# Projections with three slots of normalised x and of its transpose, and another order of work in a batch

## The diff under test

`xn` and `xnT` get a third slot each: the third of `xn` is `v_st`, which is idle in this stage, and the third of `xnT` is a tensor that lies where `xgT` and `hidT` of the next stage lie. `pos_b` and the semaphores of the scatters have three slots as well. Within a turn VectorE normalises batch `f + 1` first and then takes the statistics of `f + 2`, TensorE transposes `f + 1` right after the values of `f`, and ScalarE copies it there. The load of x comes earlier on its queue. An expert's three matrices are issued one by one between the high parts instead of together. In the last turn the ranks and the table come before the query and key pieces. The products, the transposes and the splits are the same ones as before.

```diff
--- before.py
+++ after.py
@@ -160,7 +160,7 @@
         row_of = sb("row_of", [P, TT, E])
         chosen = sb("chosen", [P, 2, TT, E])
         pos_f = sb("pos_f", [P, TT, 2])
-        pos_b = sb("pos_b", [P, 2, TT, 2], I32)
+        pos_b = sb("pos_b", [P, 3, TT, 2], I32)
         wsum = sb("wsum", [P, TT])
         wrec = sb("wrec", [P, TT])
         pos_all = sb("pos_all", [P, B * TT, 2])
@@ -216,7 +216,11 @@
         th, hg, hid = tiles_at(4 * C, 2, C), tiles_at(6 * C, 2, C), tiles_at(8 * C, 2, C)
         yt = tiles_at(10 * C, 2, C)
 
+        with nc.sbuf_tensor("xnT_third", [P, CC, T], F32) as xnT_third:
+            pass
         xgT, hidT = (sb(n, [P, 2, 2, C], F32R) for n in ("xgT", "hidT"))
+        xn_slots = [xn[:, 0, :, :], xn[:, 1, :, :], v_st[:, :, :]]
+        xnT_slots = [xnT[:, 0, :, :], xnT[:, 1, :, :], xnT_third[:, :, :]]
 
         ident, tri, ones = (consts[:, c:c + P] for c in (C_ID, C_TRI, C_ONE))
         iota_e = consts[:, C_IOTA:C_IOTA + TT * E].rearrange("p (t e) -> p t e", t=TT)
@@ -254,7 +258,7 @@
         logits_done, route_chain, route_ready = sems("logits_done", "route_chain", "route_ready")
         rk_full, row_done, rank_chain, egap_done, pos_ready = sems("rk_full", "row_done", "rank_chain", "egap_done", "pos_ready")
         ct_full = sem("ct_full")
-        scattered = sems("scattered0", "scattered1")
+        scattered = sems("scattered0", "scattered1", "scattered2")
         tab_chain, tab_ready, tab_out, tab_in, rows_ready = sems("tab_chain", "tab_ready", "tab_out", "tab_in", "rows_ready")
         halves_set, zeroed, pad_out, spare_out = sems("halves_set", "zeroed", "pad_out", "spare_out")
         xg_in = [sem(f"xg_in{s}") for s in range(4)]
@@ -320,8 +324,12 @@
         def expert_weights(eng, e):
             wait_if(eng, wlo_done, e)
             settle(eng)
-            for src, dst in ((wg, staged_gu[:, :, 0:C]), (wu, staged_gu[:, :, C:2 * C]), (wd, staged_d)):
-                eng.dma_start(dst, src[e:e + 1, :, :].rearrange("e (k p) n -> p (e k) n", p=P)).then_inc(staged_in, 16)
+            for n in range(3):
+                expert_matrix(eng, e, n)
+
+        def expert_matrix(eng, e, n):
+            src, dst = ((wg, staged_gu[:, :, 0:C]), (wu, staged_gu[:, :, C:2 * C]), (wd, staged_d))[n]
+            eng.dma_start(dst, src[e:e + 1, :, :].rearrange("e (k p) n -> p (e k) n", p=P)).then_inc(staged_in, 16)
 
         def zero_pads(eng, experts):
 
@@ -420,6 +428,10 @@
                 if f in (2, 3):
                     qk_landed(1)
                     load_stack(0, 0, range(4 * (f - 2), 4 * (f - 2) + 4))
+                if more == 3:
+                    sp.wait_ge(ln_done, TT * f + 2 * TT)
+                    settle(sp)
+                    load_x(f + 3, 1 - s)
                 if has_back(f):
                     store_qk(f - 1, 0)
                     store_qk(f - 1, 1)
@@ -427,11 +439,6 @@
                     zero_pads(sp, range(E // 2))
                 if has_back(f):
                     store_qk(f - 1, 2)
-                if more == 3:
-                    sp.wait_ge(ln_done, TT * f + 2 * TT)
-                    settle(sp)
-                    load_x(f + 3, 1 - s)
-                if has_back(f):
                     store_qk(f - 1, 3)
 
             projections(sp, project, lambda a, s: None)
@@ -439,8 +446,8 @@
 
             sp.wait_ge(tab_in, 16)
             sp.wait_ge(spare_out, 16 * SPARE_TILES)
-            for s in range(2):
-                sp.wait_ge(scattered[s], 16 * 2 * TT * (B // 2))
+            for s in range(3):
+                sp.wait_ge(scattered[s], 16 * 2 * TT * len(range(s, B, 3)))
             sp.wait_ge(pad_out, 16 * E)
             xg_t = xg_scr.rearrange("(n p) c -> n p c", p=P)
 
@@ -563,7 +570,7 @@
                 for k in range(CC):
                     wait_if(pe, xnT_done, 2 * a - 1 + k)
                     for t in range(TT):
-                        last = pe.transpose(a_xt_ps[:, k, P * t:P * t + P], xn[:, s, t, P * k:P * k + P], ident)
+                        last = pe.transpose(a_xt_ps[:, k, P * t:P * t + P], xn_slots[a % 3][:, t, P * k:P * k + P], ident)
                     last.then_inc(axt_full, 1)
 
             def ranks(a):
@@ -579,7 +586,7 @@
                 for t in range(TT):
                     wait_if(pe, v_copied, TT * f + (t - 1))
                     for k in range(CC):
-                        last = pe.matmul(v_ps[:, t % 2, 0:VR], xnT[:, s, k, P * t:P * t + P], wvr_s[:, k, :],
+                        last = pe.matmul(v_ps[:, t % 2, 0:VR], xnT_slots[f % 3][:, k, P * t:P * t + P], wvr_s[:, k, :],
                                          start=(k == 0), stop=(k == CC - 1))
                     last.then_inc(v_full, 1)
 
@@ -587,13 +594,14 @@
                 w, t = (wq_s, wk_s)[m % 2], m // 2
                 wait_if(pe, lo_done, 4 * a + (m - 1))
                 for k in range(CC):
-                    last = pe.matmul(p_ps[:, m % 2, :], w[:, k, P * t:P * t + P], xnT[:, s, k, :], start=(k == 0), stop=(k == CC - 1))
+                    last = pe.matmul(p_ps[:, m % 2, :], w[:, k, P * t:P * t + P], xnT_slots[a % 3][:, k, :], start=(k == 0), stop=(k == CC - 1))
                 last.then_inc(qk_full, 1)
 
             def first_scores(k):
 
                 if k == 0:
                     pe.wait_ge(stack_in[0], 16 * STACK_DMAS)
+                pe.wait_ge(xnT_done, 2 * min(B, FIRST + k // 2 + 2))
                 wait_if(pe, max_done, k)
                 j, t = k // TT, k % TT
                 for r in range(2):
@@ -604,28 +612,29 @@
 
             def project(f, s, more):
                 values_and_logits(f, s)
+                if more:
+                    if f > FIRST:
+                        pe.wait_ge(max_done, 2 * (f - FIRST))
+                    transpose_x(f + 1, 1 - s)
+                if more == 0:
+                    ranks(f)
+
+                    pe.matmul(ct_ps[:, 0:E], ones, seen[:, :], start=True, stop=True).then_inc(ct_full, 1)
                 if has_back(f):
                     queries_keys(f - 1, 1 - s, 0)
                     if f >= FIRST:
                         first_scores(2 * (f - FIRST))
                     queries_keys(f - 1, 1 - s, 1)
                 else:
-                    transpose_x(f + 1, 1 - s)
                     output_bias()
                     pe.wait_ge(prep_done, 4)
-                ranks(f)
-                if more == 0:
-
-                    pe.matmul(ct_ps[:, 0:E], ones, seen[:, :], start=True, stop=True).then_inc(ct_full, 1)
+                if more:
+                    ranks(f)
                 if has_back(f):
                     queries_keys(f - 1, 1 - s, 2)
                     if f >= FIRST:
                         first_scores(2 * (f - FIRST) + 1)
                     queries_keys(f - 1, 1 - s, 3)
-                if more and has_back(f):
-                    if f >= FIRST:
-                        pe.wait_ge(max_done, 2 * (f - FIRST) + 2)
-                    transpose_x(f + 1, 1 - s)
 
             def finish_projections(a, s):
                 for m in range(4):
@@ -840,7 +849,7 @@
             def copy_xnT(a, s):
                 for k in range(CC):
                     act.wait_ge(axt_full, 2 * a + (k + 1))
-                    act.copy(xnT[:, s, k, :], a_xt_ps[:, k, :]).then_inc(xnT_done, 1)
+                    act.copy(xnT_slots[a % 3][:, k, :], a_xt_ps[:, k, :]).then_inc(xnT_done, 1)
 
             def weight_exp(a):
 
@@ -870,23 +879,30 @@
                 act.wait_ge(v_copied, TT * f + TT)
                 settle(act)
                 act.dma_start(rows_of(v_scr, f), v_out_st[:, :, 0:C]).then_inc(v_out, 16)
+                if more:
+                    copy_xnT(f + 1, 1 - s)
+                else:
+                    weight_exp(f)
                 if has_back(f):
                     high_part(f - 1, 0)
-                else:
-                    copy_xnT(f + 1, 1 - s)
                 if more:
-                    expert_weights(act, f + 1)
+                    act.wait_ge(wlo_done, f + 1)
+                    settle(act)
+                    expert_matrix(act, f + 1, 0)
                 if has_back(f):
                     high_part(f - 1, 1)
-                weight_exp(f)
+                if more:
+                    expert_matrix(act, f + 1, 1)
+                    weight_exp(f)
+                else:
+                    act.wait_ge(tab_ready, 1)
+                    act.dma_start(tab_scr, tab_i[:, :]).then_inc(tab_out, 16)
                 if has_back(f):
                     high_part(f - 1, 2)
-                    if more == 0:
-                        act.wait_ge(tab_ready, 1)
-                        act.dma_start(tab_scr, tab_i[:, :]).then_inc(tab_out, 16)
+                if more:
+                    expert_matrix(act, f + 1, 2)
+                if has_back(f):
                     high_part(f - 1, 3)
-                    if more:
-                        copy_xnT(f + 1, 1 - s)
                 if more:
```

(31 more changed lines are left out.)

## The program it belongs to

```python
x  : [8, 512, 256]                    # 8 batches of 512 tokens
xn = (x - mean) / sqrt(var + 1e-5)
q = xn @ Wq.T + bq + 4 * (xn @ Aq.T @ Bq.T)      # v in the same way, k without the addition
out = softmax(q k / sqrt(16)) v                   # 16 heads of 16
attn = out @ Wo.T + bo
logits = xn @ router_w + router_b                 # 8 experts, the best 2, softmax over the two
ffn = sum over the 2: weight * ((silu(xn @ gate) * (xn @ up)) @ down)
return x + attn + ffn
```

## Baseline

| what | value |
|---|---|
| median of 3 runs | 826.15 us (823.28 to 828.92) |
| the profiled execution's own time | 821.19 us |
| span of the profile | 819.4 us |
| mean granted clock of TensorE, as a share of full speed | 0.942 |
| PE, DVE, ACT, POOL busy over the span | 90%, 73%, 52%, 31% |
| PE busy from 80 to 100 us | 13.36 us |
| DMA rate over the whole span | 134 GB/s |

### Profiler output for the unedited kernel

The page is one execution under the profiler, slowest core; times in us unless marked ns, Lnnn a source line. Parts: engine busy times, 40 slices in busy tenths (PEclk is TensorE's granted clock), DMA queues, the critical chain, the costliest instruction groups (busy, mean ns, idle before and its releaser), DMA issues.

```text
span 819.4 us, 17901 instructions
## 1 busy us (share of the span) xinstructions
PE 734.6 (90%) x4946; PEld 416.9 (51%) x4947; DVE 596.2 (73%) x1241; ACT 422.5 (52%) x881; POOL 250.5 (31%) x309
## 2 busy tenths in 40 slices
PE   4757677885799999998799999999999999999997
PEld 3524334433688888887533444444434444444443
DVE  4646577662477777765688989989898998989931
ACT  2223233312233333332246768868677786868874
POOL 1474635540000000000006420816326072450814
PEclk9879989887999999999757999999999999999999
DMA  7277877765433333325406344544545435344220
GB/s 239 90 239 223 277 224 254 230 182 156 150 97 102 102 102 102 103 91 150 148 2 157 86 111 132 121 110 105 141 111 137 110 111 129 104 116 130 80 66 27
DMA packets 74156, 109.54 MB, mean 134 GB/s; under 512 B 12260, under 2 KB 45190, under 8 KB 74118
## 3 DMA queue, kind: packets, MB, share of 16 engines
q1 hardware_dynamic: 56034, 81.26, 34.0%
q0 software_dynamic: 6144, 16.79, 7.9%
q10 hardware_dynamic: 11940, 11.04, 4.4%
HBM read 63.36 MB, written 45.09 MB: 132 GB/s over the span
## 4 chain that ended last, share of the span: by engine, by line
PE 71%; DVE 5%; SPq 3%; issue 3%; ACT 1%; ACTq 1%; DMA 1%; DVEq 0%
PE o_ps L795 18%; PE s_ps L739 16%; PE st_ps L783 15%; PE s_ps L698 7%; PE st_ps L688 3%; PE st_ps L673 2%; PE st_ps L723 2%; PE st_ps L582 1%; SPq L454 1%; DVE nmax L1206 1%; PE st_ps L680 1%; PE st_ps L754 1%; PE st_ps L668 1%; PE o_ps L754 1%; DVE nmax L1075 1%
## 5 line engine op out<-in xcount | busy, mean ns | idle before, releaser
L963 ACT ACTIVATE probs<-st_ps 128x512 f32<-128x512 f32 x512 | 278.0, 596 | 109.4 <-PE st_ps L783 104.5
L1206 DVE TENSOR_REDUCE nmax<-s_ps 128x2 f32<-128x1024 f32 x248 | 302.7, 1225 | 21.3 <-PE s_ps L698 18.8
L795 PE MATMUL o_ps<-probs,v_aug 128*32 128x256 f32 x2048 | 168.2, 401 | 0.2 <-ACT probs L963 0.2
L783 PE MATMUL st_ps<-stack 50*128 50x512 f32 x512 | 145.0, 510 | 4.7 <-issue 3.7
L698 PE MATMUL s_ps<-stack 48*128 48x512 f32 x496 | 113.1, 422 | 1.3 <-DVE nmax L1206 1.2
L1298 POOL COPY v_aug<-v_st 128x256 f32<-128x256 f32 x32 | 12.7, 401 | 321.8 <-DMA v_st<-v_scr 216.0
L783 PEld LDWEIGHTS st_ps<-stack 50*128 50x128 f32 x512 | 58.8, 188 | 95.7 <-ACT probs L963 45.3
L739 PE MATMUL s_ps<-wgu_hi,xgT 128*128 x288 | 106.0, 407 | 1.2 <-DVE xgT L1214 0.6
L922 ACT ACTIVATE work<-s_ps 128x256 f32<-128x256 f32 x72 | 27.6, 383 | 122.3 <-PE s_ps L739 122.3
L795 PEld LDWEIGHTS o_ps<-probs,v_aug 128*32 128x32 f32 x2048 | 40.9, 109 | 95.3 <-ACT probs L963 51.9
L1278 POOL DMA_INDIRECT xg_scr<-work,pos_b x64 | 66.0, 1032 | 38.3 <-issue 18.1
(11 more groups left out here) (147 smaller groups left out, 960.2 us busy)
## 6 DMA issues: line engine op xcount, KB each, us to landing
qk_scr<-stack SPq DMA_DIRECT2D x64, 256.0 KB
stack<-qk_scr SPq DMA_DIRECT2D x128, 128.0 KB, 2.9
work<-xg_scr SPq DMA_DIRECT2D x72, 128.0 KB, 2.1
yg_scr<-work SPq DMA_DIRECT2D x72, 128.0 KB, 1.7
work<-in_x SPq DMA_DIRECT2D x16, 512.0 KB, 4.0
stack<-qk_scr SPq DMA_DIRECT2D x128, 64.0 KB, 3.0
v_scr<-work ACTq DMA_DIRECT2D x8, 512.0 KB, 5.4
v_st<-v_scr SPq DMA_DIRECT2D x8, 512.0 KB
```

Source lines behind the costliest of these rows:

```text
L783: pe.matmul(st_ps[:, RING_BANK[(g, n)], :], stack[rows, g, 1, T * j + P * t:T * j + P * t + P], stack[rows, g, 0, T * j:T * j + T], start= ...
L795: last = pe.matmul(o_ps[32 * j:32 * j + 32, n:n + T // 2], v_aug[:, g, t, j, :], probs[:, t % 2, T * j + n:T * j + n + T // 2], start=(t = ...
L963: act.activation(probs[:, t % 2, T * j:T * j + T], st_ps[:, RING_BANK[(g, n)], :], ACT.Exp, scale=float(D) ** -0.5).then_inc(exp_done, 1)
L1206: dve.tensor_reduce(nmax[:, g % 2, :, k], s_ps[:, h:h + 2, :], X, ALU.max, negate=True).then_inc(max_done, 1)
```

## On the chip

Slower: a run takes 1.3% more time than it did.

The changed kernel takes 834.47 us (median of 8 runs, 829.02 to 855.40), the kernel before 825.21 us (8 runs, on the same chip). In some executions, the one of 855.40 us among them, the clock is lower and the time some per cent longer; medians and ranges here hold them, ratios leave them out. The ratio is 1.013, with a 95% interval of 1.0089 to 1.0172: slower by 1.3%, where 812 us had been forecast. The profiled execution took 837.7 us.

A forecast was written before the change was run, and what follows sets the result against it. A chain hopping between engines was taken to bound each projection batch, with DMA close behind. Keeping 2 us of the 3.3 per batch, 14 us in all, took 826 to 812 us, range 799 to 826.

The forecast's parts named there:

- 14 us of gain on those slots: Projections: 2 us of the 3.3 kept per batch, 14 us in all, taking 826 to 812 us.
- the cost of the late weights: End of a batch: ScalarE waits 2 or 3 us for down weights now issued only after the third high part.
- the last turn: Last batch of the projections: ranks first should bring the last scatter and the table forward by some 2 us.
- the gain of the shorter chain: Projections: value products follow the last key product at once, at most 23 us for seven batches, 14 us kept.
- A chain that hops between engines bounds a batch, with the DMA close behind: Projections: about 19 us a batch, no engine full (TensorE 13.4 of 20, VectorE 12.6), DMA at 0.89 and 265 GB/s.
- The DMA caps the gain at 22 us: Projections: 32.69 MB took 145 us at 225 GB/s; at 265 GB/s 123 us, so the gain is at most 22 us.
- Taking normalisation, transposes and their copy out of the chain saves up to 3.3 us per batch: Before the value products, 118.99 to 122.25 us: TensorE nearly idle for 3.3 us; at most 23 us for seven batches.
- The late issue of the down weights costs 2 or 3 us a batch: End of a batch: ScalarE waits 2 or 3 us if the weights take half their earlier landing time; value copies wait too.
- the whole gap of 23 us: Projections: the 3.3 us per batch with TensorE nearly idle before the value products, at most 23 us for seven batches.
- The forecast's unfavourable case: Down weights land 13 us after issue in most batches, ending the batch: seven times 2 us more, 840 us.
- Ranks first in the last batch bring the scatter and the table forward by 2 us: Last batch of the projections: ranks first bring the last scatter and the table forward by some 2 us, an estimate.

## Afterwards

### Why the prediction was wrong

The change made the kernel slower by 1.3% (834.47 against 825.21 us), and 812 us had been forecast. The main cause of the loss is that the three matrices of an expert are issued one by one between the high parts, the last of them one high part before it is needed. Three pairs of kernels that differ in this alone agree on about 0.9%. With the matrices issued together the changed kernel took 825.23 us instead of 834.47; with the last turn also in its old order it took 822.57 us instead of 830.58; and the kernel before took 831.46 us instead of 825.86 when it was given only this split. The ratio of the last pair is 1.0090 (1.0017 to 1.0163); the others are known to some 0.7% to 0.9% either way, and it is the agreement of the three that carries the figure.

By the ratios to the kernel before, the parts add up. The split issue costs 0.9% (some 7 us) and the new last turn 0.6% (some 5 us). The third slots with the early normalisation and transposes, alone, give 0.2%, which is inside their interval (0.9979, 0.9913 to 1.0044). The forecast had put 14 us of gain on those slots, net of the late weights. So the steps that failed are these: the cost of the late weights was sized too small, the last turn had the wrong sign, and the gain of the shorter chain did not arrive while the DMA traffic was as it is.

How the split costs its time is shown less well than that it does. In the changed kernel ScalarE waits for the down weights in all seven turns, 34.6 us in all against 6.3 before. But in the one profile with the matrices together the waits only moved to the stores, and the first expert tile was loaded at 201.30 us, as in the changed kernel (201.38). In the other two pairs the profiles do show it: 190.64 against 196.12 us, and 192.50 against 201.84.

Point by point:

- **A chain that hops between engines bounds a batch, with the DMA close behind.** This failed as the picture of the whole stage. With 6.4 MB of stores left out of the projections and the attention reading the first batch's queries and keys throughout, the old order alone fell from 830.86 to 814.27 us, with its chain unchanged. So the traffic was already costing time and was not only close behind.
- **The DMA caps the gain at 22 us.** The cap was 8 us above the 14 us that the forecast used, so it held nothing back. It took the 265 GB/s of the busiest 20 us as a rate that the whole stage could hold, although a turn needs some 4.3 MB in 19.1 us at the 225 GB/s that the stage had. No order with full traffic went above 232 GB/s from 35 to 166 us; if that is the most that can be held, an estimate of the room is 1 to 2 us of the stage. The kernel that kept the third slots and the early normalisation, with the two costly parts undone, ended near that: 822.57 us against 825.86.
- **Taking normalisation, transposes and their copy out of the chain saves up to 3.3 us per batch.** The mechanism was right. The value products do start without waiting for the transposes. With 6.4 MB less of traffic this order, with the two costly parts undone, beat the old one by 14.5 us (799.77 against 814.27 us), or 1.2% by the ratios to the kernel before. With full traffic it gained 0.2%. There, in the kernel with the matrices together, turns of 18 us were followed by one in which the down weights took 19 us to land. That points to the DMA traffic as what took the gain, but the growth from 0.2% to 1.2% is about as large as its uncertainty, so it is likely and not shown. The runs do not part the bytes from the number of packets or from the landing time of the stores either.
- **The late issue of the down weights costs 2 or 3 us a batch.** It was seen, but undersized twice. In the sum only 1.3 us a batch was taken off (3.3 down to 2), less than the 2 or 3 us named; with those, 0.3 to 1.3 us a batch would have been left, 2 to 9 us in all. And the waits were longer: the weights landed 7.7 us after their issue in the median, and ScalarE waited 2.8 to 7.5 us, 4.9 on average. The value copies stand behind that wait, so TensorE filled its two banks and stopped for 37.2 us in seven turns, which was more than the whole gap of 23 us that the change had closed. The forecast's unfavourable case had this mechanism, with a time of 840 us, but asked for a landing time of 13 us in most batches; 7.7 us was enough.
- **Ranks first in the last batch bring the scatter and the table forward by 2 us.** The store of the table is issued 11.2 us after the last value copy instead of 11.6, and it is not what the experts wait for last. ScalarE reloads the table into SBUF behind the four high parts of the batch before, and those now wait for the routing: from the last value copy to the first expert tile it became 29.6 us instead of 25.4. With the old last turn alone put back it was 26.9 us, and the kernel took 830.58 us instead of 834.47; in the pair with the matrices together it was 822.57 instead of 825.23. That is 0.6% both times. Each of these steps is smaller than the interval of a single comparison, so it rests on the two pairs and the trace agreeing.

On DMAs from several engines, the Trainium skill, page "DMA: Bandwidth & Descriptors", section "Issuing engines are not separate DMA queues", says that those initiated by ScalarE, SyncE or GpSimd run on the same 16 DMA engines and interleave. The traces agree: weights from ScalarE's queue, stores of SP and scatters of GpSimd share 209 to 232 GB/s in the six orders with full traffic. When the changed kernel's weights were issued together, its waits for weights fell by 14.3 us and its waits for stores rose by 13.9.

Two things stay open. It was not found what holds the mean of the stretch from 35 to 166 us at about 230 GB/s with the DMA share at 0.74 to 0.77, when the old order reached 265 GB/s at 0.89 from 80 to 100 us, and the new order with less traffic 267 at 0.88 from 60 to 100. And it was not found by which path the split issue delays the old order by 9.3 us, when ScalarE's waits for the weights grow by 3.2 us only. Behind the first expert tile, where the work is unchanged, the changed kernel's profile takes 634.5 us and that of the kernel before 626.9, at a clock of 0.94 after 420 us against 0.98. The profiles of the four other kernels with full traffic have 626.0 to 632.0 us there, at 0.96 to 0.98, so most of that can be the difference of two executions; whether a part belongs to the change is not shown.

### What to carry to other kernels

Before shortening a chain, divide the stage's bytes by the stage's own mean rate, and ask whether any stretch as long as the stage has ever gone faster; the peak of one turn need not be a rate for seven. A mean rate that does not rise after a reordering proves no limit, as it is the same bytes over the same time. The test is to take bytes out of the old order and of the new one and to see whether the reordering then pays. A load that must be there at the end of a turn is issued as soon as its buffer is free, with the landing time under load as its price (here 8 to 19 us), not that of a quiet queue. And when a change has several parts, time each by itself: here the two that looked like details cost more than the main one gave.

### What was not expected of the hardware

A transfer of 256 KB, issued behind two others of its size, took 19.1 us to land (issued at 146.18 us, and ScalarE went on at 165.42), while the DMA engines moved 244 GB/s from 140 to 150 us and 209 GB/s from 150 to 166 us. The median in that kernel was 9.9 us, and in the new order with 6.4 MB of stores left out 6.4 us. ScalarE's waits for weights and stores together stayed nearly the same when the changed kernel's weights were issued together, 42.1 and 41.7 us: the place of the wait moved, and its size hardly did. With the last turn in the old order the same move took the sum from 40.3 to 35.7 us. And the waits of one engine are no measure of the time: the kernel before had 15.5 us of them, 26 us less than the kernel with the matrices together, and was as fast.
